# First attention's scores: queries 128 to 255 as three products of rounded part and remainder

## What was changed

For queries 128 to 255, q is kept as qH and qL and k as kH and kL, and the scores are three accumulated fp32r products. For queries 0 to 127 both stay plain fp32, and q_sb and k_sb shrink to 128 columns. ScalarE writes qH and q_sb in two copies, and kH in place of k_sb. VectorE forms qL and kL and copies k_sb from PSUM. TensorE waits for q_low and k_low before it reuses the bank. The new tiles lie in space used later by acH and acL, so the first loads of those wait for the last scores. Some constants' semaphores are merged, and unused ones are removed.

```diff
+        kH, kL = (sb(n, [P, 2, SEQ], F32R, early) for n in ("kH", "kL"))
+        qL = sb("qL", [P, 2, P], F32R, early)
...
-        k_sb = sb("k_sb", [P, 2, SEQ], F32, p1)
+        k_sb = sb("k_sb", [P, 2, P], F32, p1)
-        q_sb = sb("q_sb", [P, 2, SEQ], F32, p1)
+        q_sb, qH = sb("q_sb", [P, 2, P], F32, p1), sb("qH", [P, 2, P], F32R, p1)
...
                 sp.wait_ge(c_kept, 32 * NB)
+                sp.wait_ge(s_mm, nth(NQ))
                 load_turned(sp, 0, 0)
...
ScalarE, kv(b, par):
-                        act.activation(k_sb[h * DK:(h + 1) * DK, par, :], prep_bank[0:DK, 0:SEQ], ACT.Copy)
+                        act.activation(kH[h * DK:(h + 1) * DK, par, :], prep_bank[0:DK, 0:SEQ], ACT.Copy)
ScalarE, q(b0, p):
-                    act.activation(q_sb[:, :, :], prep_bank[:, :].rearrange("p (a n) -> p a n", a=2), ACT.Copy,
+                    act.activation(qH[:, :, :], prep_bank[:, :].rearrange("p (a n) -> p a n", a=2)[:, :, P:SEQ], ACT.Copy,
+                                   scale=DK ** -0.5)
+                    act.activation(q_sb[:, :, :], prep_bank[:, :].rearrange("p (a n) -> p a n", a=2)[:, :, 0:P], ACT.Copy,
                                    scale=DK ** -0.5).then_inc(q_done, 1)
VectorE:
+                def k(b, par, src=prep_bank):
+                    dve.wait_ge(kv_done, nth(b + 1))
+                    for h in range(2):
+                        dve.tensor_tensor(kL[h * DK:(h + 1) * DK, par, :], src[0:DK, 0:SEQ], kH[0:DK, par, :].bitcast(F32), ALU.subtract)
+                    for h in range(2):
+                        i = dve.tensor_copy(k_sb[h * DK:(h + 1) * DK, par, :], src[0:DK, 0:P])
+                    i.then_inc(k_low, 1)
+
+                def q(b0, p):
+                    u = b0 * QB + p
+                    dve.wait_ge(q_done, nth(u + 1))
+                    dve.scalar_tensor_tensor(out=qL[:, :, :], in0=prep_bank[:, :].rearrange("p (a n) -> p a n", a=2)[:, :, P:SEQ],
+                                             scalar=DK ** -0.5, in1=qH[:, :, :].bitcast(F32), op0=ALU.mult,
+                                             op1=ALU.subtract).then_inc(q_low, 1)
...
VectorE, step(b0, r):
                         xT(nb, npar)
+                    if ok and r % QB == 2:
+                        k(nb, npar)
...
                         stats(second, spar)
+                    if there(b0, r + 2):
+                        q(b0, r + 2)
TensorE, v(b), q(b0, p):
                     pe.wait_ge(kv_done, nth(b + 1))
+                    pe.wait_ge(k_low, nth(b + 1))
...
                     pe.wait_ge(q_done, nth(u))
+                    pe.wait_ge(q_low, nth(u))
...
TensorE, scores(b0, p):
-                    for even, odd in (((0, 0), (0, 1)), ((0, 1), (0, 0)), ((1, 0), (1, 1)), ((1, 1), (1, 0))):
-                        for h, (pr, t) in enumerate((even, odd)):
+                    for pr in range(2):
+                        for h in range(2):
                             rows = slice(h * DK, h * DK + DK)
-                            if (pr, t, h) == (1, 1, 0):
-                                pe.wait_ge(s_odd, nth(u + 1))
-                            i = pe.matmul(s_at[(pr, h)][t], q_sb[rows, pr, t * P:(t + 1) * P],
-                                          k_sb[rows, par, 0:(t + 1) * P], start=True, stop=True)
-                            if (pr, t, h) == (0, 1, 1):
-                                i.then_inc(s_odd, 1)
+                            pe.matmul(s_at[(pr, h)][0], q_sb[rows, pr, :], k_sb[rows, par, :], start=True, stop=True)
+                    pe.wait_ge(q_low, nth(u + 1))
+                    for pr in range(2):
+                        for n, (qp, kp) in enumerate(((qH, kH), (qH, kL), (qL, kH))):
+                            for h in range(2):
+                                rows = slice(h * DK, h * DK + DK)
+                                if (pr, n, h) == (1, 0, 0):
+                                    pe.wait_ge(s_odd, nth(u + 1))
+                                i = pe.matmul(s_at[(pr, h)][1], qp[rows, pr, :], kp[rows, par, :], start=(n == 0), stop=(n == 2))
+                                if (pr, n, h) == (0, 2, 1):
+                                    i.then_inc(s_odd, 1)
                     i.then_inc(s_mm, 1)
```

More of the change, by code:

```diff
@@ L102, in flamingo @@
             "u_T", "u_qT", "u_kT", "u_mm", "u_vec", "u_high", "u_low", "u_vecs"))
-        const_done, const_bf16 = sem("const_done"), sem("const_bf16")
+        const_done, const_late = sem("const_done"), sem("const_late")
         CONSTS = 5
@@ L147, in chunk_normalise @@
             i.then_inc(n_xn, 1)
+        early = ExitStack()
+        kH, kL = (sb(n, [P, 2, SEQ], F32R, early) for n in ("kH", "kL"))
+        qL = sb("qL", [P, 2, P], F32R, early)
+        early.close()
         acH, acL = (sb(n, [P, 2, KD, SEQ], F32R) for n in ("acH", "acL"))
@@ L237, in flamingo @@
         kv_mm, kv_done, v_mm, v_done = (counted(n) for n in ("kv_mm", "kv_done", "v_mm", "v_done"))
-        q_mm, q_done = counted("q_mm"), counted("q_done")
+        q_mm, q_done, q_low, k_low = (counted(n) for n in ("q_mm", "q_done", "q_low", "k_low"))
         s_mm, max_done, exp_done, inv_done, norm_done = (counted(n) for n in (
@@ L264, in flamingo @@
         c_kept = sem("c_kept")
-        t_ones, t_part, t_total, t_mean, t_quant, t_clip, t_turn, t_act, t_dve, t_rnd = (sem(n) for n in (
-            "t_ones", "t_part", "t_total", "t_mean", "t_quant", "t_clip", "t_turn", "t_act", "t_dve", "t_rnd"))
+        t_part, t_total, t_mean, t_quant, t_clip, t_turn, t_act, t_dve = (sem(n) for n in (
+            "t_part", "t_total", "t_mean", "t_quant", "t_clip", "t_turn", "t_act", "t_dve"))
         z_xn, z_max, z_dq, z_xq = (counted(n) for n in ("z_xn", "z_max", "z_dq", "z_xq"))
-        z_dq0, z_deq, z_h2, z_rd, z_xm = (counted(n) for n in ("z_dq0", "z_deq", "z_h2", "z_rd", "z_xm"))
+        z_deq, z_h2, z_rd, z_xm = (counted(n) for n in ("z_deq", "z_h2", "z_rd", "z_xm"))
         r_mean, r_sq, r_eps, r_rstd = (counted(n) for n in ("r_mean", "r_sq", "r_eps", "r_rstd"))
         z_zd, z_sc, z_resd = counted("z_zd"), counted("z_sc"), counted("z_resd")
-        z_xT, z_xTs, z_g, z_u, z_silu, z_h, z_hmax, z_hdq = (counted(n) for n in (
-            "z_xT", "z_xTs", "z_g", "z_u", "z_silu", "z_h", "z_hmax", "z_hdq"))
+        z_xT, z_xTs, z_g, z_u, z_silu, z_h = (counted(n) for n in (
+            "z_xT", "z_xTs", "z_g", "z_u", "z_silu", "z_h"))
         z_hq, z_hT, z_hTs, z_d, z_res = (counted(n) for n in ("z_hq", "z_hT", "z_hTs", "z_d", "z_res"))
@@ L600, in _ @@
                 layernorm(0)
-                pool.tensor_copy(ident16[:, :], ident[:, :]).then_inc(const_bf16, 1)
+                pool.tensor_copy(ident16[:, :], ident[:, :]).then_inc(const_late, 1)
                 low_part(pool, WO)
                 loop(pool, step)
-                pool.memset(ones[:, :], 1.0).then_inc(t_ones, 1)
+                pool.memset(ones[:, :], 1.0).then_inc(const_late, 1)
                 bias(1)
@@ L671, in step4 @@
                         pool.tensor_scalar(zrd[:, n % 4:n % 4 + 1], of_h(zdq2, n), dmean[:, 0:1], 1.0, ALU.mult, ALU.mult).then_inc(z_rd, 1)
-                pool.memset(rnd[:, :], ROUND).then_inc(t_rnd, 1)
+                pool.memset(rnd[:, :], ROUND).then_inc(const_late, 1)
                 loop4(step4, -5)
@@ L908, in step3 @@
                         act.activation(warm[:, :], gates[:, 0:1], ACT.Silu)
-                        act.wait_ge(t_rnd, 1)
+                        act.wait_ge(const_late, 3)
                 loop3(act, step3)
@@ L1087, in _ @@
                 low_part(dve, WQ)
+                k(0, 0)
                 dve.wait_ge(gates_done, 1)
@@ L1259, in q @@
                     if ok:
-                        pe.wait_ge((cT_low, xT_low, kv_done, v_done)[(p - 2) % QB], nth(nb + 1))
+                        pe.wait_ge((cT_low, xT_low, k_low, v_done)[(p - 2) % QB], nth(nb + 1))
                     for pr in range(2):
@@ L1274, in scores @@
                     if j == 0:
-                        pe.wait_ge(kv_done, nth(b + 1))
+                        pe.wait_ge(k_low, nth(b + 1))
                     pe.wait_ge(q_done, nth(u + 1))
                     pe.wait_ge(max_done, nth(4 * u))
-                    for even, odd in (((0, 0), (0, 1)), ((0, 1), (0, 0)), ((1, 0), (1, 1)), ((1, 1), (1, 0))):
-                        for h, (pr, t) in enumerate((even, odd)):
+                    for pr in range(2):
+                        for h in range(2):
                             rows = slice(h * DK, h * DK + DK)
-                            if (pr, t, h) == (1, 1, 0):
-                                pe.wait_ge(s_odd, nth(u + 1))
-                            i = pe.matmul(s_at[(pr, h)][t], q_sb[rows, pr, t * P:(t + 1) * P],
-                                          k_sb[rows, par, 0:(t + 1) * P], start=True, stop=True)
-                            if (pr, t, h) == (0, 1, 1):
-                                i.then_inc(s_odd, 1)
```

(6 more changed lines are left out.)

## The computation

```python
q = (Q @ W_q).reshape(B, Sq, 16, 64).transpose(0, 2, 1, 3)   # Q = layernorm(x)
k = K @ W_k                                                  # K = V = ctx_1024
v = V @ W_v
scores = jnp.einsum('bhqd,bkd->bhqk', q, k) / jnp.sqrt(jnp.float32(D_K))
scores = jnp.where(causal[None, None], scores, NEG_INF)
attn = jax.nn.softmax(scores, axis=-1)
out = jnp.einsum('bhqk,bkd->bhqd', attn, v)
out = out.transpose(0, 2, 1, 3).reshape(B, Sq, 1024)
return out @ W_o
```

## The kernel as it stood

| | |
|---|---|
| median of 3 runs | 869.39 us (867.9 to 871.23) |
| profiled execution | 869.17 us, span 867.1 us, granted clock 0.998 |
| TensorE matmul busy | 846.0 us (98%) |
| ScalarE (ACT) busy | 657.8 us (76%) |
| VectorE (DVE) busy | 580.7 us (67%) |
| GpSimd (POOL) busy | 452.3 us (52%) |
| score matmuls, L1284 | 101.0 us, 1024 records, 18.2 to 509.7 us |

### Its profile

One profiled execution on the slowest core, in us unless ns is written; L12 is line 12 of the kernel. 1 busy time (PEld: TensorE's weight loads), 2 busy tenths in 40 slices (PEclk: granted clock), 3 DMA queues, 4 the chain that ended last, 5 costly groups with the idle time before them and its releaser, 6 DMA issues.

```text
span 867.1 us, 22604 instructions
## 1 busy us (share of the span) xinstructions
PE 846.0 (98%) x6913; PEld 718.6 (83%) x6928; DVE 580.7 (67%) x2140; ACT 657.8 (76%) x1865; POOL 452.3 (52%) x887
## 2 busy tenths in 40 slices
PE   8899999999999999999999999999999999899997
PEld 7798888988889888898898887666799998477775
DVE  3466666665666666666566767665577776888884
ACT  4677788777877778777787867866466667899996
POOL 2655555355355555535535562434477764466652
PEclk9999999999999999999999999999999999999999
DMA  8400110110111011011003020000022220011111
GB/s 207 141 24 28 49 48 0 49 48 0 48 48 34 15 48 48 0 48 48 0 24 122 2 98 2 1 1 1 25 75 74 74 74 26 1 38 37 37 39 48
DMA packets 31416, 37.53 MB, mean 43 GB/s; under 512 B 6017, under 2 KB 22529, under 8 KB 31361
## 3 DMA queue, kind: packets, MB, share of 16 engines
q1 hardware_dynamic: 31072, 36.85, 13.3%
q10 hardware_dynamic: 288, 0.00, 0.0%
HBM read 24.26 MB, written 12.58 MB: 42 GB/s over the span
## 4 chain that ended last, share of the span: by engine, by line
PE 88%; DVE 4%; issue 3%; ACT 3%; POOL 2%; DMA 0%; DVEq 0%; SPq 0%; POOLq 0%; ACTq 0%
PE banks L1284 11%; PE banks L1311 11%; PE banks L1326 10%; PE banks L1266 10%; PE banks L1297 10%; PE banks L1505 5%; PE banks L1566 5%; PE banks L1376 3%; PE banks L1607 3%; PE banks L1594 3%; PE banks L1664 2%; PE banks L1494 2%; PE banks L1212 2%; PE banks L1235 2%; PE banks L1363 2%
## 5 line engine op out<-in xcount | busy, mean ns | idle before, releaser
L540 POOL TENSOR_SCALAR probs<-probs,rowinv 128x128 f32<-128x128 f32 x256 | 97.0, 379 | 159.3 <-DVE rowinv L953 157.8
L712 ACT ACTIVATE probs<-probs,negmax 128x256 f32<-128x256 f32 x256 | 128.0, 500 | 0.0
L541 POOL TENSOR_SCALAR probs<-probs,rowinv 128x256 f32<-128x256 f32 x256 | 123.6, 483 | 0.0
L1297 PE MATMUL banks<-ident,probs 128*128 128x128 f32 x768 | 107.7, 276 | 2.0 <-POOL probs L541 2.0
L947 DVE CUSTOM_DVE_ANT_0 probs<-banks,mask 128x256 f32<-128x256 f32 x256 | 107.4, 420 | 0.0
L953 DVE RECIPROCAL rowinv<-rowsum 128x4 f32<-128x4 f32 x128 | 22.4, 175 | 119.7 <-ACT probs L712 119.6
L1284 PE MATMUL banks<-k_sb,q_sb 64*128 64x256 f32 (+1 forms) x1024 | 101.0, 337 | 0.7 <-ACT q_sb L703 0.4
L710 ACT ACTIVATE probs<-probs,negmax 128x128 f32<-128x128 f32 x256 | 100.9, 394 | 0.8 <-DVE negmax L947 0.8
L1284 PEld LDWEIGHTS banks<-k_sb,q_sb 64*128 64x128 f32 x1024 | 85.2, 187 | 15.4 <-issue 11.1
L1311 PE MATMUL banks<-probsT,v_sb 128*64 128x256 f32 (+1 forms) x1024 | 97.3, 332 | 0.0
L1297 PEld LDWEIGHTS banks<-ident,probs 128*128 128x128 f32 x768 | 87.7, 142 | 5.2 <-POOL probs L541 4.3
(11 more groups left out here) (240 smaller groups left out, 2359.8 us busy)
## 6 DMA issues: line engine op xcount, KB each, us to landing
x_all<-in_x_dram SPq DMA_DIRECT2D x16, 256.0 KB, 2.8
ctx_sb<-in_ctx_dram SPq DMA_DIRECT2D x16, 256.0 KB, 3.0
ctx_turned_high<-cTH SPq DMA_DIRECT2D x16, 256.0 KB, 2.4
ctx_turned_low<-cTL SPq DMA_DIRECT2D x16, 256.0 KB, 2.6
acH<-ctx_turned_high SPq DMA_DIRECT2D x16, 256.0 KB, 2.6
acL<-ctx_turned_low SPq DMA_DIRECT2D x16, 256.0 KB, 2.9
out_dram<-x_all SPq DMA_DIRECT2D x16, 256.0 KB, 2.1
raw<-in_L_xattn_W_q_dram SPq DMA_DIRECT2D x1, 1024.0 KB, 7.9
```

What stands on the lines that cost most here:

```text
L540: pool.tensor_scalar(probs[:, r, 0:P], probs[:, r, 0:P], rowinv[:, r, 0:1], 1.0, ALU.mult, ALU.mult)
L541: pool.tensor_scalar(probs[:, r, P:BLK], probs[:, r, P:BLK], rowinv[:, r, 1:2], 1.0, ALU.mult, ALU.mult).then_inc(norm_done, 1)
L712: act.activation(probs[:, r, P:BLK], probs[:, r, P:BLK], ACT.Exp, bias=negmax[:, r, 1:2], scale=-1.0, accum_out=rowsum[:, r, 1:2]).then_in ...
L1297: i = pe.transpose(pT_bank[h][:, n * P:(n + 1) * P], probs[:, r, c:c + P], ident[:, :])
```

## Timing with the edit

The edit cost 2.5% of the run time.

The kernel after takes 890.71 us (median of 4 runs, 889.33 to 891.8), the kernel before 869.43 us on the same chip: ratio 1.0246, interval 1.0234 to 1.0258. It is 21.3 us slower; the profiled execution's span grew by 22.8 us, from 867.1 to 889.9.

What follows compares the result with a forecast made beforehand. TensorE was taken to bound the first attention. 64 score blocks each 0.19 us shorter give 12 us, less 2 us for waits from k work: 10 us less, 859 us, range 848 to 873.

Steps and rivals of the forecast that it cites:

- TensorE sets the pace: First attention, 180 to 240 us: TensorE is busy all 60 us, so shortening its own work should shorten the span.
- the two heads overlap: Score block, queries 128 to 255: twelve half-row products of 0.12 us overlap by head, so six pairs cost about 0.72 us.
- plain fp32 products left in a score block: Score block: the four plain fp32 products left have a third of the present columns, an estimated 0.50 us.
- about 0.1 us for the wait between the two pairs: Score block: allowance for the wait between the two pairs, within a block of 1.32 us against 1.51 before.
- the six pairs of split products: Score block, queries 128 to 255: six overlapping pairs of 256-column split products, about 0.72 us.
- the new VectorE work on k: Once in four steps: about 1.3 us on VectorE, ahead of the second row maximum; 2 us taken off in all.
- some steps with k: Steps with k work, ahead of the second row maximum and a transposed copy: some will wait, 2 us in all.
- The extra work on q: Each step: two q copies cost ScalarE 0.2 us more, VectorE half of 0.69; chain needs 1.4 of 1.95 us.
- The rival that I named: Score block: half-row split products do not overlap, 1.4 us, block 2.0 us, about 900 us; any slower result had chance 0.15.
- the gain from the products that the forecast counted on: Score blocks: 1.32 us instead of 1.51, 0.19 us less in each of 64, 12 us in all.

## Looking back

### Why the prediction was wrong

The prediction was 10 us less (859 us); the kernel became 21.3 us slower (869.43 to 890.71 us). The main cause is a wait that the new order of the score products moved onto the path. A score block computes two pairs of heads, now each with three split products for queries 128 to 255. The second pair writes, for head 0, into the PSUM bank in which head 1 of the first pair has just been accumulated, and a semaphore makes TensorE wait until that is finished. In the kernel before, four products lay between the signal and the wait; after, none. Exchanging the banks of the second pair, so that the wait is on a product long done, brought the time from 890.71 to 876.34 us, 14.4 of the 21.3, and the score block from 1.68 to 1.35 us. On the need for that wait the Trainium skill, "TensorEngine Tiling (Array Packing)", "Gotcha 1: PSUM Pressure", says that different row tiles cannot access the same PSUM bank at the same time and that software must synchronise them. No run here leaves the wait out, so the need itself is not shown. The trace shows what the synchronising costs: 0.34 us from one triple to the next instead of 0.12, and 0.23 instead of 0.12 to the start behind it.

Point by point:

- That TensorE sets the pace was right in the main: from 180 to 240 us it is busy 59.30 of the 60 us after as well, and with the banks exchanged 0.33 us out of a score block came back as 0.32 or 0.33 us in three of four kinds of step. In the fourth, the one with the v transposes, TensorE waits for the probabilities, and 0.03 us came back.
- That the two heads overlap was right. Pairs of split products on half rows start 0.11 to 0.12 us apart, as products on all rows do (0.12). The Trainium skill, "TensorE: Matmul & The Clock Gate", "Measured speedup vs the span model", puts a further tile of a pack at about 4 ns; the trace agrees as far as its steps of 10 ns can tell, since a pair takes no longer than one product.
- The plain fp32 products left in a score block were put at 0.50 us and took 0.46.
- The step that failed: "about 0.1 us for the wait between the two pairs". It cost 0.33 us a block (1.68 us with it, 1.35 without), in 64 blocks. No row stood behind the 0.1: before, the wait was off the path, and I did not ask which products now stand between its signal and it. A smaller error beside it: the six pairs of split products take 0.88 us without the wait and not 0.72, since the first start after the plain products (0.20 us) and the change back to all rows (0.22) each cost about 0.1 more. So the block came to 1.68 us, not 1.32, and not to the 1.51 of the kernel before.
- A second step failed: the new VectorE work on k was put at 2 us in all and cost 9.0 (the kernel after took 881.74 us without it in the steps). Its duration was nearly right, 0.85 + 0.58 us against 1.3 for each batch; its place was what counted. It starts only after three ScalarE copies, it holds the bank that the q products of the same step need (0.33 us), and it pushes row maxima, statistics and GpSimd's scaling back so that the transposes of the next step wait as well (0.2 to 0.3 us). The forecast had "some steps with k" waiting; the delay of the q products stands in the profile's list of waits 15 times (4.3 us of idle weight load), once for each batch whose k is made in the steps.
- The prologue was not in the sum, without a reason given. There the k work stands behind the 2.29 us subtraction for the q weights; TensorE stood still for 2.92 us and then, in the profiled execution, ran at the lower clock. Without this one piece the first score block started at 18.43 instead of 22.52 us and the kernel took 887.43 us, 3.3 us less.
- The extra work on q (a second copy, a subtraction) was judged rightly as far as the runs show. With the banks exchanged, the two kinds of step that neither make k and v nor turn v took 7.54 us against 7.70 before, which is what the score block gained (1.51 to 1.35 us), and the list of waits of the kernel after has the score block waiting for q's remainder once in the whole execution, 0.2 us. Whether this work has a part in the late probabilities of the step with the v transposes is not shown.
- The rival that I named, halves that do not overlap (900 us), did not occur; the time lay on its side, but from other causes. With the wait between the pairs gone and the k work left out of steps and prologue, the kernel took 862.3 us: the gain from the products that the forecast counted on is there, 6.7 us of it, and the three costs together, 28.4 us, are about four times as much. That kernel lacks work which the result needs; with only the wait gone, the change still costs 7.3 us (876.34 against 869.04).

### What to carry to other kernels

When products that run at the same time on the two halves of the rows are reordered, list for every semaphore wait between them how many products stand between its signal and it; here a wait that cost nothing stopped TensorE for 0.33 us a block when that number went from four to none, and exchanging two PSUM addresses undid it. A short piece of work that the change gives to another engine is priced by who waits behind it, the next user of the same bank and everything later in that engine's order, not by its duration. The prologue needs a line in the sum of its own: here VectorE does a piece of 2.29 us there, and what was put behind it came late.

### What the runs showed of the hardware that was not expected

- The clock's fall after the same standstill did not come in every execution. In the profile of the kernel after, TensorE stands still for 2.92 us in the prologue, and the mean granted clock is 0.62 from 17.0 to 19.3 us and 0.51 from 19.3 to 21.0; for the kernel without k work in the steps (2.93 us) it is 0.71 and 0.50. The kernel with exchanged banks has the same wait of 2.93 us, and yet its profile shows full clock behind it; its first score block starts at 20.87 us, where the kernel after started at 22.52. Its profiled run took 874.03 us, its three others 876.26 to 876.59. Its row for the first of these stretches has the granted clock, 1.00, in the third number from the end:

```profile
17.00:19.30 2.30, 2.30 (x21) 2.30 (x22) 0.82 (x4) 0.28 (x1) 0.00 (x0) 1.00 1.06 137
```

  So the wait and the clock can be told apart: with the wait and full clock the first score block starts 2.4 us later than in the kernel without the k work in the prologue (20.87 against 18.43 us), and the fall adds 1.7. The times agree: at a mean granted clock of 0.999 the kernel after has one run of 889.33 us, and the kernel without this k work has two of 886.7, 2.6 us less. The profiled execution of the kernel after is its slowest run (891.8 us, 0.995), which is why its span grew by more than the median.

- A wait for TensorE's own running products costs more than the idle time that the profile's list of waits gives for it. The weight loads idled 0.26 us a block, and the block became 0.33 us longer: 0.22 us at the border, and 0.11 at the start behind it.
